# Routed rows turned by VectorE instead of TensorE, and another order of loads and splits in the first batch

### What is the reference?

```python
# x, ctx_1024: (16, 128, 256), cond_1024: (16, 256), all float32
# attention: queries from 128 latents per batch, keys and values from 128 context rows + the latents
x   = layer_norm(ctx) * ln1_w + ln1_b
lat = (layer_norm(layernorm(x_in)) * ln2_w + ln2_b) * (1 + cond) + cond
q, (k, v) = lat @ Wq.T, split(concat(x, lat) @ Wkv.T)        # 16 heads of 64
x_out = x_in + softmax(q k / 8) v @ Wo.T
# experts: 2048 rows, 8 experts, each row goes to the best one
xn = layernorm(x_out); best = argmax(xn @ router); g = sigmoid(max score)
routed = (silu((g*xn) @ w1[best]) * ((g*xn) @ w3[best])) @ w2[best]      # 256 -> 704 -> 256
out = x_out + (silu(xn @ ws1) * (xn @ ws3)) @ ws2 + routed
```

### What was edited?

In the routed tiles the first two still have their rows turned by TensorE (now with features in another order, every second column, and with w1 and w3 permuted on the host to match). From the third on, four loads of 64 columns each bring a tile's rows to the partitions so that VectorE's transposition of 32x32 blocks finishes the turn; ScalarE issues the four loads and no longer copies the turned rows. The row numbers of these tiles come in one load. In the first batch the query weights come in two halves, two small loads go to ScalarE's queue, three later weights are loaded after the next inputs, VectorE alone writes the low parts of the first half's key weights and of the inputs, and the next batch's rows are normalised later.

```diff
-            sp.dma_start(LNP[:, :, :], a["ln"]).then_inc(d_small, 16)
-            sp.dma_start(COND[:, :, :], a["cond"]).then_inc(d_small, 16)
...
+            def load_queries(H):
+                part = slice(INNER // 2 * H, INNER // 2 * (H + 1))
+                sp.dma_start(WQ[:, :, part], a["wq_t"].rearrange("(k p) e -> p k e", p=128)[:, :, part])\
+                  .then_inc(d_wq[H], 16)
             load_keys(0)
-            sp.dma_start(WQ[:, :, :], a["wq_t"].rearrange("(k p) e -> p k e", p=128)).then_inc(d_wq, 16)
+            load_queries(0)
+            load_queries(1)
             load_keys(1)
...
             norms(0)
-            pool.wait_ge(v_xn1, 1)
-            keys_lo(pool, 0, 1, p_wk_lo)
-            pool.wait_ge(a_ctx0, 1)
-            pool.tensor_tensor(KVL[0][:, :, 0:P], KVF[0][:, :, 0:P], KVH[0][:, :, 0:P].bitcast(FP32),
-                               ALU.subtract).then_inc(p_ctx0, 1)
-            pool.wait_ge(a_kvh, 1)
-            pool.tensor_tensor(KVL[0][:, :, P:KEYS], KVF[0][:, :, P:KEYS], KVH[0][:, :, P:KEYS].bitcast(FP32),
-                               ALU.subtract).then_inc(p_kvl, 1)
-            norms(1)
             for k in (1, 0):
                 keys_lo(pool, 1, k, p_wk_lo)
+            norms(1)
...
+            act.dma_start(LNP[:, :, :], a["ln"]).then_inc(d_small, 16)
+            act.dma_start(COND[:, :, :], a["cond"]).then_inc(d_small, 16)
             keys_hi(0)
...
+            q_hi(0, 0)
             keys_hi(1)
-            q_hi(0, 0)
...
-            keys_lo(dve, 0, 0, v_wk_lo)
+            for k in (1, 0):
+                keys_lo(dve, 0, k, v_wk_lo)
+            dve.wait_ge(a_ctx0, 1)
+            dve.wait_ge(a_kvh, 1)
+            dve.tensor_tensor(KVL[0][:, :, :], KVF[0][:, :, :], KVH[0][:, :, :].bitcast(FP32),
+                              ALU.subtract).then_inc(v_kvl0, 1)
+            q_lo(0, 0)
             norm_stats(1)
-            q_lo(0, 0)
+            k_lo(0, 0, 0)
+            k_lo(0, 0, 1)
             norm_rows(1)
-            k_lo(0, 0, 0)
             transpose_inputs(1)
-            k_lo(0, 0, 1)
...
-            pe.wait_ge(d_wq, 16)
             q_unit(0, 0, 0, 0)
-            pe.wait_ge(v_wk_lo, 1)
-            pe.wait_ge(p_wk_lo, 1)
-            pe.wait_ge(p_ctx0, 1)
+            pe.wait_ge(v_wk_lo, KD)
...
         XS = [sb(f"XS{i}", [128, DI]) for i in range(2)]
+        XQ = [t[:, 0:D].rearrange("p (i f) -> p i f", i=4) for t in XS]
-        XST = [sb(f"XST{i}", [128, KD, P]) for i in range(2)]
+        XST = [sb(f"XST{i}", [128, 4, KD, 32]) for i in range(2)]
...
+            def load_blocks(t, par):
+                if isinstance(t, int) and t < 2 * BLOCKS:
+                    act.wait_ge(a_who, t - 1)
+                else:
+                    act.wait_ge(v_xst, t - 1 - BLOCKS)
+                rows = tile_rows(xs, t).rearrange("(i b) f -> b i f", i=4)
+                for j in range(4):
+                    act.dma_start(XQ[par][32 * j:32 * (j + 1), :, :], rows[:, :, 64 * j:64 * (j + 1)])\
+                       .then_inc(d_xs[par], 16)
...
+            def turn_rows(t, par):
+                dve.wait_ge(d_xs[par], rows_loaded(t, par))
+                dve.wait_ge(t_eh, t - 1)
+                dve.transpose(XST[par][:, :, :, :], XQ[par].rearrange("p i (r k) -> p i k r", k=KD)).then_inc(v_xst, 1)
...
                 output(t - 1, 1 - par, n)
                 gate_lo(t, par)
+                if not (isinstance(t, int) and t + 2 >= NT):
+                    turn_rows(t + 2, par)
...
-                        last = pe.matmul(h[:, P * c:P * (c + 1)], lhs13(W13[par], k, c), XST[par][:, k, :],
+                        last = pe.matmul(h[:, P * c:P * (c + 1)], lhs13(W13[par], k, c), XST[par][:, :, k, :],
                                          start=k == 0, stop=k == KD - 1)
...
-            def routed(t, par, following=True):
-                if following:
-                    ex(t + 1, 1 - par)
+            def routed(t, par):
                 eh(t, par)
                 ey(t - 1, 1 - par)
```

More of the change, by code:

```diff
@@ L224, in attention_part @@
         d_rr = sem("d_rr")
-        d_wq = sem("d_wq")
+        d_wq = [sem(f"d_wq{i}") for i in range(2)]
         d_wk = [sem(f"d_wk{i}") for i in range(2)]
@@ L261, in attention_part @@
         a_ctx0 = sem("a_ctx0")
-        p_ctx0 = sem("p_ctx0")
+        v_kvl0 = sem("v_kvl0")
         t_warm = sem("t_warm")
@@ L380, in batch @@
                     load_inputs(sp, 1)
+                    load_late()
                 move_probs(n, 0)
@@ L405, in _, with load_late @@
                          a["wo_t"].rearrange("(k p) d -> p k d", p=128)).then_inc(d_wo, 16)
-            load_w2(sp, STAGE[:, 1, 0:FT * D].rearrange("p (k d) -> p k d", k=FT), a["ws2"], a["ws2_last"], d_w2,
-                    stacked=True)
-            sp.dma_start(mem["RT"][:, :, :], a["router"].rearrange("(k p) e -> p k e", p=128)).then_inc(d_rt, 16)
             def load_w13(k):
                 sp.dma_start(STAGE[:, k, 0:2 * F], a["ws13"][:, k, :]).then_inc(d_w13[k], 16)
-            load_w13(0)
+            def load_late():
+                load_w2(sp, STAGE[:, 1, 0:FT * D].rearrange("p (k d) -> p k d", k=FT), a["ws2"], a["ws2_last"], d_w2,
+                        stacked=True)
+                sp.dma_start(mem["RT"][:, :, :], a["router"].rearrange("(k p) e -> p k e", p=128)).then_inc(d_rt, 16)
+                load_w13(0)
             batch(0, first=True)
@@ L533, in _ @@
             norms(0)
-            pool.wait_ge(v_xn1, 1)
-            keys_lo(pool, 0, 1, p_wk_lo)
-            pool.wait_ge(a_ctx0, 1)
-            pool.tensor_tensor(KVL[0][:, :, 0:P], KVF[0][:, :, 0:P], KVH[0][:, :, 0:P].bitcast(FP32),
-                               ALU.subtract).then_inc(p_ctx0, 1)
-            pool.wait_ge(a_kvh, 1)
-            pool.tensor_tensor(KVL[0][:, :, P:KEYS], KVF[0][:, :, P:KEYS], KVH[0][:, :, P:KEYS].bitcast(FP32),
-                               ALU.subtract).then_inc(p_kvl, 1)
-            norms(1)
             for k in (1, 0):
                 keys_lo(pool, 1, k, p_wk_lo)
-            for k in (1, 0):
-                for i in range(2):
+            norms(1)
+            pool.wait_ge(v_cxn, 1)
+            for i in range(2):
+                for k in (1, 0):
                     values_lo(pool, k, i, p_wv_lo)
@@ L620, in exps @@
                 elif p == 0:
-                    act.wait_ge(p_wk_lo, 3)
+                    act.wait_ge(p_wk_lo, KD)
                     act.wait_ge(p_wv_lo, 4 * H)
-                    act.wait_ge(v_wk_lo, 1)
+                    act.wait_ge(v_wk_lo, KD)
                 for own in range(2):
@@ L754, in modulate @@
                 wait_inputs(dve, n)
-                if not isinstance(n, int) or n > 1:
-                    dve.wait_ge(p_kvl, n - 1)
+                if not isinstance(n, int) or n > 2:
+                    dve.wait_ge(p_kvl, n - 2)
                 keys = KVF[par][:, :, :].rearrange("p k (t i q) -> p k t i q", t=2, i=4)
@@ L964, in q_unit @@
                     pe.wait_ge(v_kvf, b + 1)
+                if early(h, 2):
+                    pe.wait_ge(d_wq[h], 16)
                 if not early(h, 1):
@@ L980, in k_unit @@
                 if isinstance(h, int) and h == 1:
-                    pe.wait_ge(p_wk_lo, 3)
+                    pe.wait_ge(p_wk_lo, 2)
                 if H == 0 and i == 0:
                     pe.wait_ge(a_kvh, b + 1)
-                    pe.wait_ge(p_kvl, b + 1)
+                    if isinstance(b, int) and b == 0:
+                        pe.wait_ge(v_kvl0, 1)
+                    else:
+                        pe.wait_ge(p_kvl, b)
                 if not early(h, 2):
@@ L1073, in half @@
                         output_projection(h - 2, b - 1, H)
-                    if first and H == 0:
-                        pe.wait_ge(p_wv_lo, 4)
+                    if early(h, 2):
+                        pe.wait_ge(p_wv_lo, KD * (h + 1))
                 for tile in range(2):
@@ L1244, in experts_part @@
         XS = [sb(f"XS{i}", [128, DI]) for i in range(2)]
+        XQ = [t[:, 0:D].rearrange("p (i f) -> p i f", i=4) for t in XS]
+        WHOF = sb("WHOF", [128, NT])
         WHO = sb("WHO", [128, NT], I32)
-        XST = [sb(f"XST{i}", [128, KD, P]) for i in range(2)]
+        XST = [sb(f"XST{i}", [128, 4, KD, 32]) for i in range(2)]
         SIL = sb("SIL", [128, FT * P])
@@ L1259, in experts_part @@
         BASE = [sb(f"BASE{i}", [128, D]) for i in range(2)]
+        BLOCKS = 2
         TRB = [0, 1]
@@ L1298, in experts_part @@
         a_who = sem("a_who")
+        d_who = sem("d_who")
         p_zero = sem("p_zero")
@@ L1309, in experts_part @@
         a_ex = sem("a_ex")
+        v_xst = sem("v_xst")
         t_eh = sem("t_eh")
@@ L1331, in tile_rows, with rows_loaded @@
             return t[n * P:(n + 1) * P, :] if isinstance(n, int) else t[bass.ds(n * P, P), :]
+        def rows_loaded(t, par):
+            return 16 + 32 * (t - par)
         @block.sync
```

(60 more changed lines are left out.)

### What did one profiled run look like?

The page is one execution under the profiler, slowest core; times in us unless marked ns, Lnnn a source line. Parts: engine busy times, 40 slices in busy tenths (PEclk is TensorE's granted clock), DMA queues, the critical chain, the costliest instruction groups (busy, mean ns, idle before and its releaser), DMA issues. The chain is left out here.

```text
span 698.5 us, 17927 instructions
## 1 busy us (share of the span) xinstructions
PE 683.0 (98%) x5977; PEld 632.9 (91%) x5978; DVE 466.6 (67%) x960; ACT 438.9 (63%) x1208; POOL 275.2 (39%) x431
## 2 busy tenths in 40 slices
PE   7899999999999999999999999999999999999997
PEld 7789989999899898998989978898879999999997
DVE  5778778887877877888887675365645675333333
ACT  4688887887878888788788875242334654232232
POOL 5843324243243342333556541057230453424233
PEclk9999999999999999999999999999999999999999
DMA  8353554545454454454546433003575997677660
GB/s 294 122 157 106 149 146 125 137 133 148 118 154 135 119 150 136 128 140 136 146 127 172 113 78 129 0 1 116 164 241 175 351 331 260 251 248 268 225 258 8
DMA packets 59001, 111.67 MB, mean 160 GB/s; under 512 B 13900, under 2 KB 34638, under 8 KB 56272
## 3 DMA queue, kind: packets, MB, share of 16 engines
q1 hardware_dynamic: 47072, 89.99, 41.2%
q0 software_dynamic: 8864, 18.38, 9.2%
q10 hardware_dynamic: 3024, 2.76, 1.3%
HBM read 63.74 MB, written 16.67 MB: 115 GB/s over the span
## 5 line engine op out<-in xcount | busy, mean ns | idle before, releaser
L955 PE MATMUL PS<-BIG 128*128 128x256 f32 (+1 forms) x1164 | 196.7, 323 | 1.7 <-DVE BIG L782 1.1
L955 PEld LDWEIGHTS PS<-BIG 128*128 128x128 f32 x1164 | 166.8, 191 | 16.1 <-DVE BIG L782 1.3
L629 ACT ACTIVATE PR<-PS,NMX 128x256 f32<-128x256 f32 x256 | 117.7, 475 | 4.1 <-DVE NMX L788 4.1
L1944 PE MATMUL PS<-XST,W 128*128 128x128 f32 x1012 | 116.7, 275 | 0.0
L1944 PEld LDWEIGHTS PS<-XST,W 128*128 128x128 f32 x1012 | 114.9, 192 | 0.1
L638 ACT ACTIVATE PR<-PR,RINV 128x256 f32<-128x256 f32 x256 | 105.9, 518 | 0.0
L482 POOL DMA_DIRECT2D PT<-PR x128 | 64.9, 513 | 50.3 <-DVE PR L800 42.6
L800 DVE STREAM_TRANSPOSE PR<-PR 128x512 f32<-128x512 f32 x124 | 80.5, 685 | 2.5 <-ACT PR L638 1.7
L788 DVE TENSOR_REDUCE NMX<-PS 128x4 f32<-128x1024 f32 x64 | 75.5, 1199 | 1.3 <-PE PS L1013 1.3
L975 PE MATMUL PS<-KVF,WQ 128*128 128x128 f32 x512 | 65.5, 281 | 1.7 <-DMA WQ<-in_wq_t 1.4
L1451 POOL DMA_INDIRECT out_x<-YS,WHO x23 | 31.9, 1386 | 88.5 <-DVE YS L1811 61.0
(11 more groups left out here) (186 smaller groups left out, 1178.0 us busy)
## 6 DMA issues: line engine op xcount, KB each, us to landing
W<-in_w SPq DMA_DIRECT2D x21, 1408.0 KB
PT<-PR SPq DMA_DIRECT2D x368, 64.0 KB, 2.3
PT<-PR POOLq DMA_DIRECT2D x128, 64.0 KB, 2.5
W<-in_w SPq DMA_DIRECT2D x8, 640.0 KB
turned<-CXN SPq DMA_DIRECT2D x15, 256.0 KB, 2.0
INT<-turned POOLq DMA_DIRECT2D x56, 64.0 KB, 2.7
xs_sorted<-C SPq DMA_DIRECT2D x26, 128.5 KB, 3.2
W<-in_w SPq DMA_DIRECT2D x8, 352.0 KB
```

Source lines behind the costliest of these rows:

```text
L629: last = act.activation(probs, logits, ACT.Exp, bias=NMX[:, g, own, p % 2:p % 2 + 1], accum_out=SUM[:, p, own:own + 1])
L955: last = pe.matmul(dst, stat(s, k), mov(m, k), start=n == 0, stop=n == len(todo) - 1)
L1944: last = pe.matmul(h[:, P * c:P * (c + 1)], lhs13(W13[par], k, c), XST[par][:, k, :], start=k == 0, stop=k == KD - 1)
```

### What were the times without the change?

| | us |
|---|---|
| median of three executions | 699.16 (697.88 to 699.66) |
| the profiled execution, time | 700.27 |
| the profiled execution, span | 698.5 |
| TensorE busy | 683.0 (98%) |
| VectorE busy | 466.6 (67%) |
| ScalarE busy | 438.9 (63%) |
| GpSimd busy | 275.2 (39%) |

### Did it help?

The kernel needs nearly the same time, 0.34% less.

The changed kernel takes 696.07 us (median of 10, 694.90 to 697.63); the kernel before took 698.40 us in its ten runs beside it (697.73 to 699.66). The ratio is 0.9966, with a 95% interval of 0.9958 to 0.9975: 2.3 us were gained where 7 us had been forecast, and the time lies just above the forecast range (689.8 to 695.8 us). The profiled execution of the changed kernel took 697.63 us, the longest of its ten, so its waits are at the upper end.

A forecast was written before the change was run, and what follows sets the result against it. The prediction took TensorE to bound the kernel, busy for 683.0 of 698.5 us. From 699.2 us it took 4.6 us (routed tiles) and 2.4 us (first batch), giving 692.2 us, with a range of 689.8 to 695.8 us.

The forecast's parts named there:

- TensorE's work that was removed: Routed tiles: the pair of turning matmuls, 0.22 us of a 7.14 us tile, leaves 21 of 23 tiles, gaining 4.6 us.
- The step that failed: Routed tiles: VectorE's transposition and ScalarE's four DMA issues replace the pair on engines idle over a third of the span.
- The first batch: Before the first logits: TensorE's waits of 1.35 us (query weights) and 2.11 us (keys' low part) shrink, gaining 2.4 us.
- The amount held back: First batch: 1.06 us of 3.46 us not counted, for the first key unit awaiting VectorE and later GpSimd work.
- The rival, small packets and full DMA engines: Routed tiles: late weights or rows cost 0.6 us in each of 21, 12.6 us, giving 704.8 us; slower's chance 0.04.

### Why was the prediction right in the first batch and wrong in the routed tiles?

**The main cause.** The turning matmuls were taken from TensorE, but the four load issues that replace them were put ahead of the silu in ScalarE's program, behind a wait for VectorE's transposition. That closed a loop between ScalarE and VectorE (turn, four issues, silu, product, high part, low part, turn) that takes about 7.1 us, while TensorE's tile without the pair takes 6.91 us. So TensorE waited for the low part that its output product reads: in thirteen tiles in a row this product began 0.14 to 0.27 us behind the end of that part. The tiles lasted 7.10 us in the mean in the profiled execution, the slowest of the ten, against 7.13 us before. With the same loads issued by SyncE the kernel took 693.54 us against 699.30 us before (ratio 0.9914), and with ScalarE issuing them at places where it waits anyway 693.41 us (0.9927); the change itself has 0.9966. By these ratios 2.7 to 3.6 us of 698.4 us were lost to the place of the issues, out of the 4.6 us that the routed tiles should have gained; much of the rest is one early tile that waited for its weights, told below.

**Which gain was left.** With the first batch's part alone the kernel took 696.45 us against 698.56 us (ratio 0.9968), with the routed part alone 698.50 us (1.0002). All that can be measured of the 2.3 us comes from the first batch.

**TensorE's work that was removed: right.** The pair was priced at 0.22 us of a 7.14 us tile, 4.6 us for 21 tiles. Tiles that wait for nothing last 6.91 to 6.92 us; where the issues were moved, nearly all do. The other way of reading the rows, with steps in the array that are not next to each other, costs TensorE nothing: a hidden matmul takes 276 ns against 275 ns.

**The step that failed.** The prediction let the work that comes in place of the pair run "on engines that are idle for more than a third of the span", with rows that are "wanted only a whole tile after their buffer is free". Both hold, near enough (ScalarE was idle for 37% and VectorE for 33% of the span), and neither is what counts. Before the change ScalarE's longest idle time in a tile, 3.2 us in the mean (61.6 us in 19 waits), came just before the silu, while it waited for TensorE. The issues took 1.8 to 2.5 us in most tiles, and they couldn't begin when this idle time began, since they waited for VectorE's turn, which ended 1.6 us after the high part. What was left of the idle time was too short for them: one silu started 2.9 us after the end of the product that it reads. A share of busy time doesn't show this; the order within the tile does, and it could be read beforehand: in the program the loads of a tile wait for a transposition that stands behind the low part of the tile before.

**Ahead of the first routed tiles** the same cost shows by itself: the four issues of the third tile, ahead of the first split of output weights, took 2.90 us in the trace, the copy of the second tile's rows came late, and from tile 0 to tile 1 TensorE took 14.87 us instead of 13.51 us. With the issues moved to SyncE or behind the high part it took 13.30 us, which is the old time less one pair.

**The first batch: right, its size partly by luck.** Of two waits with 3.46 us together, 2.4 us were forecast to go, and 2.2 us were measured with the first batch's part alone (1.3 to 3.1 us by the interval of the ratio). The first logits came 2.50 us earlier: the wait ahead of them, 2.11 us, is gone, but the one for the query weights only fell from 1.35 to 0.95 us. The amount held back, 1.06 us, was set aside for a first key unit that waits for VectorE and for later work on GpSimd. The first key unit waited for nothing. In its place TensorE waited 1.63 us for VectorE's low part of the next keys, and 1.43 us (0.49 us before) in the second batch, until 0.10 us after GpSimd had written the low part of that batch's inputs; together these left a lead of 1.72 us at the first output projection.

**The rival, small packets and full DMA engines: small.** It was put at 0.6 us in each tile, 12.6 us. Where nothing else holds the tiles, one of them waits 0.78 or 0.85 us, early, where the DMA engines are 0.92 to 0.97 busy. This wait is for late weights. The profile names no releaser for it, but the trace has the times at which the parts of a load report: the last part of that tile's hidden weights landed at 566.62 us and its product began at 566.72 us with ScalarE's issues at their new places, at 560.47 and 560.56 us with SyncE's, and at 568.80 and 568.89 us in the changed kernel itself, where the tile before it thereby lasted 8.08 us, 1.2 us too long. In the later tiles of the two runs with the issues moved under 0.1 us is lost in this way. These three loads took 9.4 to 9.7 us to land; the longest took 8.75 us in the kernel before and 8.58 us with the first batch's part alone, and in both of these the rows of a tile come in one load. That the small packets made them longer is likely, but no run isolates it: the shorter tiles also ask for weights sooner. The packets do cost the DMA engines time, as these rows of ScalarE's queue show (packets, MB and share of 16 engines, from 540 us to near the end), of the kernel before and of the changed one:

```profile
q10 hardware_dynamic: 2594, 2.37, 4.8%
```

```profile
q10 hardware_dynamic: 10368, 2.36, 7.7%
```

Four times as many packets for the same bytes take 1.6 times the share. The Trainium skill, "DMA: Bandwidth & Descriptors", section Specifications, asks for transfers of at least 512 bytes for the full rate; packets of 256 bytes fall short here in the same direction.

### What carries over to other kernels?

When work is taken from the engine that bounds the kernel and given to others, follow the new instructions in the order of each engine's program, once around the loop of a tile, and add up the durations: idle time is only free if it lies where the new work may run. A DMA issue holds up what stands behind it in the program of the engine that gives it, so it belongs behind the work that others wait for, or on an engine that computes nothing. And a loop that closes through a wait has to be shorter than the bottleneck's tile, or it becomes the bottleneck, though its two engines were busy for only 62% and 69% of the span here.

### What was not expected of the hardware?

An issue of one quarter of a tile's rows (32 KB, in 256-byte pieces) costs ScalarE about as much as one of the whole (128.5 KB) had: 0.42 us in the median in the changed kernel, and 0.33 us where ScalarE issued the same loads at other places, against 0.34 us. It varies far more: up to 1.81 us where the others had stayed under 0.40 us. On SyncE, behind the issue of the weights, four of them took 3.93 us in one tile, which cost nothing there.

ScalarE issues DMAs while its own activation runs. In the run in which ScalarE issues the loads behind the silu in tiles 1 to 6 and behind the high part in the later ones, two issues or more of each late tile begin beside an activation, as its timeline shows for one:

```profile
608.72 0.74 ACT L1589 ACTIVATE MRH<-ROWS 128x640 fp32r<-128x640 f32 x1 [1.29 <-DVE ROWS L1813]
608.88 0.81 ACTq L1540 DMA_DIRECT2D XS<-xs_sorted  x2
```

The two were issued from 608.88 us on, within the activation that began at 608.72 us. So issues that stand behind an activation can hide beneath it, while one that stands behind them waits: in the changed kernel a silu began at 604.94 us, when the four issues ahead of it had ended at 604.77 us.
